# A transformer kernel: the layer norm after the mixing for images 0 to 45 on VectorE instead of ScalarE, and a newly computed order of instructions up to the first logits

## The chip, the cores and the metric

The kernel runs on one core of one Trainium2 chip. The metric is the device time of one execution in microseconds (us), the median of several. TensorE multiplies matrices into PSUM; VectorE, ScalarE and GpSimd work on SBUF (VectorE and ScalarE on PSUM too); SyncE issues the DMAs. Each engine runs its own instructions strictly in the order written, and semaphores tie the engines together.

## The reference

Float32 throughout. 64 images of 3x96x96 become 37 tokens each (36 patches and one class token) of 256 channels. One causal mixing layer with 8 heads of 64 follows, then a layer norm, then a soft mixture of 64 experts with 32 slots, and a second layer norm.

```python
h = tokens(x)                                    # (64, 37, 256)
xn  = h / |h| * sqrt(256) * gamma
q, k, v = split(xn @ W_qkv + b_qkv)
re, im = pairs(xn @ W_a + b_a)                   # a complex gate per token, head and channel
a = cumulative product over tokens of sigmoid(|re+i*im|) * exp(i*angle), real part
q, k = q * a, k / clip(a, 1e-10)
o = where(causal, q k^T, 0) @ v                  # no softmax
h = layernorm(h + o @ W_out + b_out)             # the normalisation that the change moves
logits = h @ phi_w^T + phi_b                     # (64*37, 2048): dispatch and combine
h = layernorm(h + experts(h, logits))
```

## The kernel before

All 2368 tokens stay in SBUF. The images are cut into four chunks, q = 0 to 3, of 10, 18, 18 and 18 images, and the tokens of each chunk into two halves h. The mixing itself works on 22 groups g of three images (111 tokens; group 3 has one image, 37 tokens). Chunk 0 holds groups 0 to 3, chunk 1 groups 4 to 9, chunk 2 groups 10 to 15, chunk 3 groups 16 to 21.

Nothing loops in the first stage, up to the first logits. Each engine has small functions, one or a few instructions each, and a long list of calls written out in a computed order, one list for ScalarE, one for VectorE and one for TensorE. GpSimd and SyncE run plain loops. What the text below speaks of:

- TensorE: `gate` (L1338), `query` (L1355), `values` (L1367, L1369), `scores` (L1380), `attended` (L1394), `out_product` (L1406, L1411), `turn_phi` (L1421), `turn_h1` (L1431), `logits` (L1446). A `query` uses one of two PSUM banks, and waits until `project` of two earlier has read it.
- VectorE: `gate_square`, `gate_sum` (L849), `phasor_im`, `phasor_re`, then the cumulative product, a chain of 36 steps per chunk: `scan_products` (L874) and `scan_sums` (L881), each step reading the one before. Then `inverse_clamp`, `inverse_rest` (L893), `inverse_step`, and `project` (L915), which multiplies a query or key tile by the gate. `mask_half` (L938) masks the scores. `out_stats` (L946, L949, L952) takes mean and variance of a group's mixing output from PSUM bank 7, `out_norm` (L958) normalises it.
- ScalarE: `gate_copy` (L602, two instructions), `gate_squares` (L611, L613), `gate_scale` (L633), `inverse_log` (L641), `inverse_exp` (L645), `norm_square` (L562), `token_order` (L578, two), `residual_bias` (L585), `value_copy`, `attended_copy`, and `out_shift` (L663), which normalises in place of `out_norm` for groups 0 to 15.
- GpSimd: `out_rstd`, the power -0.5 of the variance (L477), and for groups 0 to 15 also the product of minus mean and that power (L480), which `out_shift` takes as its bias.

Bank 7 is the only bank for a group's output: `out_product(g+1)` waits until group g is normalised. SyncE stores each normalised group, loads the logit weights once group 10 is normalised, and loads the first 13 tiles of the normalised tokens back once groups 0 to 15 are stored. `fold_phi` on VectorE waits for those weights; `turn_phi` on TensorE for `fold_phi` and for the last `project`, number 63. After the first logits every engine runs plain loops again.

Of the kernel before, what the change touches and what calls it, by code (L numbers as in the profile page):

```python
# [6 lines left out]
def vit_tower_kernel(nc, x, tok_w, tok_b, cls_token, pos_embed, gamma, w_qkv, b_qkv, w_a, b_a,  # L7
# [46 lines left out]
    with ctx:  # L54
# [36 lines left out]
        stat = [keep.take(5) for _ in range(2)]  # L91
# [165 lines left out]
        f_half, o_nb = sem("f_half"), sem("o_nb")  # L257
# [18 lines left out]

        def by_scalar(g):

            return g < FIRST[XQ - 1]
# [164 lines left out]
        def _(pool):  # L444
# [95 lines left out]
        def _(act):  # L540
# [180 lines left out]
            norm_square(0); patch_copy(1, 10); patch_copy(1, 11); patch_copy(2, 0); patch_copy(2, 1); norm_log(0)  # L721
            norm_exp(0); patch_copy(2, 2); patch_copy(2, 3); token_order(0)
            for u in range(4, 8):
                patch_copy(2, u)
            gate_copy(0, 0, 0); residual_bias(0, 0); residual_bias(0, 1); gate_copy(0, 0, 1); patch_copy(2, 8)
            norm_square(1); patch_copy(2, 9); patch_copy(2, 10); gate_copy(0, 0, 2); gate_copy(0, 0, 3)
            patch_copy(2, 11); gate_squares(0, 0); gate_copy(0, 1, 0); patch_copy(3, 0); patch_copy(3, 1)
            gate_log(0, 0); norm_log(1); gate_mag(0, 0); norm_exp(1); gate_exp(0, 0); patch_copy(3, 2)
            patch_copy(3, 3); gate_log1p(0, 0); gate_copy(0, 1, 1); gate_scale(0, 0); token_order(1); patch_copy(3, 4)
            patch_copy(3, 5); phasor_plane(0, 0); gate_copy(0, 1, 2); residual_bias(1, 0); residual_bias(1, 1)  # L730
            gate_copy(0, 1, 3); patch_copy(3, 6); patch_copy(3, 7); gate_squares(0, 1); gate_log(0, 1)
            patch_copy(3, 8); patch_copy(3, 9); gate_mag(0, 1); gate_exp(0, 1); gate_log1p(0, 1); patch_copy(3, 10)
            patch_copy(3, 11); gate_copy(1, 0, 0); gate_scale(0, 1); norm_square(2); phasor_plane(0, 1)
            gate_copy(1, 0, 1); gate_copy(1, 0, 2); inverse_log(0, 0); gate_copy(1, 0, 3); inverse_exp(0, 0)
            gate_squares(1, 0); gate_copy(1, 1, 0); gate_log(1, 0); gate_mag(1, 0); norm_log(2); gate_exp(1, 0)
            norm_exp(2); gate_log1p(1, 0); gate_copy(1, 1, 1); token_order(2); inverse_log(0, 1); gate_copy(1, 1, 2)
            inverse_exp(0, 1); gate_scale(1, 0); gate_copy(1, 1, 3); norm_square(3); gate_squares(1, 1)
            phasor_plane(1, 0); residual_bias(2, 0); gate_log(1, 1); residual_bias(2, 1); gate_mag(1, 1); norm_log(3)
            gate_exp(1, 1); norm_exp(3); gate_log1p(1, 1); gate_copy(2, 0, 0); gate_scale(1, 1); gate_copy(2, 0, 1)
            gate_copy(2, 0, 2); phasor_plane(1, 1); gate_copy(2, 0, 3); gate_squares(2, 0); gate_copy(2, 1, 0)  # L740
            token_order(3); residual_bias(3, 0); gate_copy(2, 1, 1); gate_log(2, 0); gate_copy(2, 1, 2)
            gate_mag(2, 0); gate_copy(2, 1, 3); inverse_log(1, 0); gate_exp(2, 0); value_copy(0); gate_log1p(2, 0)
            inverse_exp(1, 0); attended_copy(0); value_copy(1); gate_scale(2, 0); value_copy(2); value_copy(3)
            gate_squares(2, 1); attended_copy(1); residual_bias(3, 1); phasor_plane(2, 0); attended_copy(2)
            out_shift(0); gate_log(2, 1); gate_mag(2, 1); attended_copy(3); inverse_log(1, 1); gate_exp(2, 1)
            inverse_exp(1, 1); gate_log1p(2, 1); out_shift(1); gate_scale(2, 1); gate_copy(3, 0, 0)
            gate_copy(3, 0, 1); phasor_plane(2, 1); gate_copy(3, 0, 2); out_shift(2); gate_copy(3, 0, 3)
            gate_squares(3, 0); gate_copy(3, 1, 0); gate_copy(3, 1, 1); gate_log(3, 0); gate_copy(3, 1, 2)
            out_shift(3); gate_mag(3, 0); gate_copy(3, 1, 3); gate_exp(3, 0); inverse_log(2, 0); gate_log1p(3, 0)
# [11 lines left out]
            for j in range(3, 8):  # L761
                phi_copy(j)
# [29 lines left out]
        def _(dve):  # L792
# [315 lines left out]
            for t in range(1, 4):  # L1108
                scan(0, t)
            embed(2, 2); scan(0, 4); scan_products(0, 5); gate_square(0, 1); scan_sums(0, 5)  # L1110
            for t in range(6, 12):
                scan(0, t)
# [536 lines left out]
```

## Time and profile before

| | us |
|---|---|
| median of 3 runs | 855.84 (855.74 to 856.72) |
| the profiled execution's own time | 856.47 |
| its span | 854.8 |
| TensorE busy in the span | 816.5 |
| VectorE busy | 698.6 |
| ScalarE busy | 347.0 |
| GpSimd busy | 225.9 |

The span runs from the first to the last instruction, so 1.7 us of the execution lie around it. Shares of the whole span mix stages: the first stage ends at about 365 us, and only there does the change touch the order. "Busy" of TensorE counts modelled ends, so the ends of two neighbours overlap by a little; whether it waits is read from the idle time in brackets of a row, [idle time <- who ended it]. A duration of VectorE or ScalarE also reaches into the next instruction; what an instruction costs its queue is the distance from its start to the next one's start.

### The profile page before, as it was taken

Reading aid. Unit: us, or ns where it says so; the run is one execution under the profiler, and the core shown is the slowest. Engines: PE = TensorE matmul, PEld = TensorE weight load, DVE = VectorE, ACT = ScalarE, POOL = GpSimd, SP = SyncE. Lnnn points to the kernel's source line nnn. Section 1 sums busy time; section 2 is a strip of 40 time slices with the busy share of each in tenths; the row PEclk is TensorE's granted clock in tenths of the full one; section 3 lists DMA queues with packets and bytes.
Section 4 is the critical chain, followed back from the end, with each engine's and each line's share of the span. In section 5 each row is a group of like instructions: output and inputs, shape, how many; then the busy total and the mean of one; then the engine's idle time right before and its main releaser. Section 6 shows DMA issues by size and latency. Waiting matters only on the chain. (4 is left out here: it accounts for less than half of the span.)

```text
span 854.8 us, 11293 instructions
## 1 busy us (share of the span) xinstructions
PE 816.5 (96%) x4170; PEld 576.6 (67%) x4170; DVE 698.6 (82%) x1160; ACT 347.0 (41%) x530; POOL 225.9 (26%) x181
## 2 busy tenths in 40 slices
PE   6999989999999999989999998999989899999997
PEld 5887666566566667846666664655656488888886
DVE  1438989989999995478999978999998699989982
ACT  2468786845852322362222233333232422222221
POOL 4320000011002111122222222322315356556562
PEclk9999999999999999999999999999999999999999
DMA  6610020000000120325354621352526633433400
GB/s 195 173 57 1 1 99 1 1 12 6 3 12 12 35 91 17 102 70 188 132 173 132 151 85 50 114 181 99 173 102 218 229 124 120 158 111 119 158 13 23
DMA packets 46205, 79.93 MB, mean 94 GB/s; under 512 B 6329, under 2 KB 34503, under 8 KB 46151
## 3 DMA queue, kind: packets, MB, share of 16 engines
q1 hardware_dynamic: 46151, 79.21, 27.9%
q8 instruction: 34, 0.56, 0.3%
q14 instruction: 20, 0.16, 0.1%
HBM read 54.43 MB, written 24.77 MB: 93 GB/s over the span
## 5 line engine op out<-in xcount | busy, mean ns | idle before, releaser
L1446 PE MATMUL PS<-arena 128*128 128x512 f32 x304 | 142.2, 602 | 7.5 <-DVE arena L991 6.8
L1458 PE MATMUL PS<-arena 128*128 128x256 f32 x608 | 141.2, 382 | 0.0
L1499 PE MATMUL PS<-arena 128*128 128x256 f32 x608 | 137.7, 379 | 0.0
L1458 PEld LDWEIGHTS PS<-arena 128*128 128x128 f32 x608 | 114.1, 190 | 34.2 <-issue 20.4
L503 POOL TENSOR_TENSOR arena<-arena 128x1024 f32<-128x1024 f32 x38 | 72.4, 1906 | 206.9 <-DVE arena L998 206.9
L1499 PEld LDWEIGHTS PS<-arena 128*128 128x128 f32 x608 | 112.4, 190 | 14.7
L680 ACT ACTIVATE arena<-arena 128x1024 f32<-128x1024 f32 x38 | 40.2, 1057 | 168.3 <-DVE arena L984 168.3
L1446 PEld LDWEIGHTS PS<-arena 128*128 128x128 f32 x304 | 56.1, 190 | 61.1 <-issue 48.3
L714 ACT ACTIVATE arena<-PS 128x512 f32<-128x512 f32 x76 | 41.3, 595 | 131.0 <-PE PS L1490 131.0
L517 POOL TENSOR_TENSOR arena<-arena 128x1024 f32<-128x1024 f32 x38 | 90.4, 2401 | 11.1 <-DVE arena L1084 11.1
L477 POOL TENSOR_TENSOR arena<-arena 111x1 f32<-111x1 f32 (+1 forms) x22 | 15.7, 715 | 286.2 <-DVE arena L952 286.2
L1355 PE MATMUL PS<-arena 128*128 128x324 f32 (+3 forms) x256 | 73.5, 431 | 4.5 <-DVE arena L915 4.5
L1338 PE MATMUL PS<-arena 128*128 128x324 f32 (+3 forms) x256 | 69.2, 417 | 1.3 <-ACT arena L602 1.3
L973 DVE TENSOR_REDUCE arena<-PS 128x16 f32<-128x512 f32 x76 | 49.9, 668 | 23.3 <-PE PS L1446 23.1
L1077 DVE TENSOR_REDUCE arena<-arena 128x64 f32<-128x2048 f32 x17 | 63.8, 3754 | 0.9 <-DMA arena<-lg_scratch 0.9
L874 DVE TENSOR_TENSOR arena<-arena 128x288 f32<-128x288 f32 (+1 forms) x144 | 60.7, 421 | 4.1 <-ACT arena L637 1.1
L1355 PEld LDWEIGHTS PS<-arena 128*128 128x128 f32 x256 | 44.9, 193 | 26.1 <-DVE arena L915 7.5
L1338 PEld LDWEIGHTS PS<-arena 128*128 128x128 f32 x256 | 47.2, 195 | 19.6 <-ACT arena L602 3.2
L915 DVE SCALAR_TENSOR_TENSOR arena<-PS,arena 128x342 f32<-128x342 f32 (+3 forms) x64 | 45.9, 736 | 6.9 <-PE PS L1355 4.2
L1255 DVE TENSOR_SCALAR arena<-arena 128x256 f32<-128x256 f32 x19 | 40.4, 2128 | 13.5 <-POOL arena L521 13.5
L1308 PE MATMUL PS<-arena 128*128 128x324 f32 (+1 forms) x192 | 50.5, 413 | 0.6 <-ACT arena L555 0.6
L991 DVE TENSOR_TENSOR arena<-PS,arena 128x1024 f32<-128x1024 f32 x38 | 46.5, 1223 | 1.3
(138 smaller groups left out, 1238.9 us busy)
## 6 DMA issues: line engine op xcount, KB each, us to landing
lg_scratch<-arena SPq DMA_DIRECT2D x38, 512.0 KB, 3.0
arena<-lg_scratch SPq DMA_DIRECT2D x19, 1024.0 KB, 5.2
arena<-in_L_ffn_expert_w_dram SPq DMA_DIRECT2D x32, 512.0 KB, 5.3
arena<-in_x_dram SPq DMA_DIRECT2D x9, 648.0 KB
h_scratch<-arena SPq DMA_DIRECT2D x21, 111.0 KB
out_dram<-arena SPq DMA_DIRECT2D x18, 128.0 KB, 1.8
arena<-in_L_ffn_phi_w_dram SPq DMA_DIRECT2D x1, 2048.0 KB, 9.7
arena<-in_L_ffn_expert_b_dram SPq DMA_DIRECT2D x4, 512.0 KB, 6.6
```

The lines of the kernel that those rows point to most:

```text
L503: g_.tensor_tensor(dn[n % 2].rearrange("p (n s) -> p n s", s=SL), dl[n % 3].rearrange("p (n s) -> p n s", s=SL), ssum[n % 2].unsqueeze(2). ...
L517: g_.tensor_tensor(part, part, weight[t % 2][:, h].unsqueeze(1).to_broadcast([NP, HE, SL]), ALU.mult).then_inc(f_cn, 1)
L874: v.tensor_tensor(four, last, by, ALU.mult).then_inc(sc_step, 1)
L973: v.tensor_reduce(smx[:, s * part:(s + 1) * part], lg_of(n)[:, s * part:(s + 1) * part], AX.X, ALU.max).then_inc(m_max, 1)
L991: v.tensor_tensor(lgs[n % 2].rearrange("p (n s) -> p n s", s=SL), lg_of(n), mxn[:, half, t].unsqueeze(1).to_broadcast([NP, HE, SL]), ALU.s ...
L1077: v.tensor_reduce(part_sum[par], lc[t % LB].rearrange("p (h n s) -> p h s n", h=2, s=SL), AX.X, ALU.add).then_inc(f_sum, 1)
L1308: ins = t_.matmul(PS[:, 4 + j % 2, 0:n], tokWT[:, kc, e * NP:(e + 1) * NP], patchT(q)[:, kc, half * PH:(half + 1) * PH, :].rearrange("p w ...
L1338: ins = t_.matmul(PS[:, u % 2, 0:(t1 - t0) * b], wa[:, k, c * 2 * NP + p:(c + 1) * 2 * NP:2], half_of(q, k, h), start=k == 0, stop=k == KD ...
L1355: ins = t_.matmul(PS[:, 2 + u % 2, 0:(t1 - t0) * b], wqkv[:, k, at:at + NP], half_of(q, k, h), start=k == 0, stop=k == KD - 1)
L1446: ins = t_.matmul(bank, h1T[:, t, k], phiT[:, k, cols], start=k == 0, stop=k == KD - 1)
L1458: ins = t_.matmul(PS[:, 4 + b, (j % 2) * D:(j % 2 + 1) * D], dn[n % 2][:, j * NP:(j + 1) * NP], h1[:, t, :], start=False, stop=False, skip ...
L1499: ins = t_.matmul(PS[:, 6 + t % 2, 0:D], ct[t % 2][:, s], yt[:, s], start=s == 0, stop=s == SC - 1)
```

## The change

`out_shift`, the helper `by_scalar`, the semaphore `o_nb` and GpSimd's second instruction are gone. `out_norm`, the same VectorE instruction that groups 16 to 21 used already, now serves all 22 groups. `stat` loses its fifth column, so everything that lies behind it in SBUF moves down by two words. The three lists of calls are computed anew; after the first logits nothing is different.

```diff
-        stat = [keep.take(5) for _ in range(2)]
+        stat = [keep.take(4) for _ in range(2)]
...
-        def by_scalar(g):
-
-            return g < FIRST[XQ - 1]
...
                 g_.tensor_tensor(stat[g % 2][0:n, 3:4], stat[g % 2][0:n, 2:3], neghalf[0:n], ALU.pow).then_inc(o_rs, 1)
-                if by_scalar(g):
-                    pool.wait_ge(o_rs, g + 1)
-                    g_.tensor_scalar(stat[g % 2][0:n, 4:5], stat[g % 2][0:n, 0:1], stat[g % 2][0:n, 3:4], -1.0, ALU.mult, ALU.mult
-                                     ).then_inc(o_nb, 1)
...
-            def out_shift(g):
-                n = toks(g)
-                act.wait_ge(o_nb, g + 1)
-                need(act, d_hn[g % 2], 16 * (g // 2))
-                a.activation(hno[g % 2][0:n], PS[0:n, 7, 0:D], ACT.Identity, bias=stat[g % 2][0:n, 4:5], scale=stat[g % 2][0:n, 3:4]
-                             ).then_inc(o_h, 1)
...
-            gate_log1p(1, 0); gate_copy(1, 1, 1); token_order(2); inverse_log(0, 1); gate_copy(1, 1, 2)
-            inverse_exp(0, 1); gate_scale(1, 0); gate_copy(1, 1, 3); norm_square(3); gate_squares(1, 1)
+            gate_log1p(1, 0); gate_copy(1, 1, 2); inverse_log(0, 1); norm_square(3); gate_copy(1, 1, 3)
+            inverse_exp(0, 1); gate_squares(1, 1); gate_scale(1, 0); norm_log(3); gate_log(1, 1); phasor_plane(1, 0)
```

The lists hold the same calls otherwise. Line numbers of the changed kernel are smaller by 8 on ScalarE and by 17 on VectorE.

ScalarE, where chunk 0 ends. Before: `gate_copy(1,1,1)`, `token_order(2)`, `inverse_log(0,1)` (720 columns, L641), `gate_copy(1,1,2)`, `inverse_exp(0,1)` (L645), `gate_scale(1,0)`, `gate_copy(1,1,3)`, `norm_square(3)`.

```order
L602 ACTIVATE arena<-PS,arena 128x18x18 x2
L578 ACTIVATE arena<-arena 128x666 x2
L641 ACTIVATE arena<-arena 128x720
L602 ACTIVATE arena<-PS,arena 128x18x18 x2
L645 ACTIVATE arena<-arena 128x720
L633 ACTIVATE arena<-arena 128x1368
L602 ACTIVATE arena<-PS,arena 128x18x18 x2
L562 ACTIVATE arena<-arena 128x1332
```

Now, from `gate_copy(1,1,2)` on (L594 is `gate_copy`, L633 and L637 are the logarithm and the exponential, L554 is `norm_square`, L625 `gate_scale`):

```order
L594 ACTIVATE arena<-PS,arena 128x18x18 x2
L633 ACTIVATE arena<-arena 128x720
L554 ACTIVATE arena<-arena 128x1332
L594 ACTIVATE arena<-PS,arena 128x18x18 x2
L637 ACTIVATE arena<-arena 128x720
L603 ACTIVATE arena<-arena 128x1296
L605 ACTIVATE arena<-arena 128x1296
L625 ACTIVATE arena<-arena 128x1368
```

The logarithm now stands behind `gate_copy(1,1,2)`, and between it and its exponential lie `norm_square(3)` and `gate_copy(1,1,3)`.

ScalarE, in the middle of chunk 1, around `gate_scale(1,1)`. Before (L602 is `gate_copy` of chunk 2, L633 `gate_scale`):

```order
L602 ACTIVATE arena<-PS,arena 128x19x18 x2
L633 ACTIVATE arena<-arena 128x1296
L602 ACTIVATE arena<-PS,arena 128x19x18 x4
L637 ACTIVATE arena<-arena 128x1296
```

Now (L570 is `token_order(3)`, L577 `residual_bias(3, ...)`, L625 `gate_scale(1,1)`):

```order
L594 ACTIVATE arena<-PS,arena 128x19x18 x4
L570 ACTIVATE arena<-arena 128x666 x2
L594 ACTIVATE arena<-PS,arena 128x19x18 x2
L577 ACTIVATE arena<-arena 128x666 x2
L625 ACTIVATE arena<-arena 128x1296
```

`gate_scale(1,1)` now has two more `gate_copy` calls, `token_order(3)` and both `residual_bias(3, ...)` in front of it.

VectorE, early in chunk 3, around the statistics of group 7. Before (L874, L881: a step of the scan; L946, L949, L952: `out_stats`; L915: `project`):

```order
L874 TENSOR_TENSOR arena<-arena 128x288
L946 BN_STATS arena<-PS 111x6
L881 TENSOR_TENSOR arena<-arena 128x2x72
L949 BN_AGGR arena<-arena 111x2
L874 TENSOR_TENSOR arena<-arena 128x288
L952 TENSOR_SCALAR arena<-arena 111x1
L915 SCALAR_TENSOR_TENSOR arena<-PS,arena 128x18x18
L881 TENSOR_TENSOR arena<-arena 128x2x72
L915 SCALAR_TENSOR_TENSOR arena<-PS,arena 128x18x18
L874 TENSOR_TENSOR arena<-arena 128x288
```

Now (all of VectorE's lines are 17 smaller: L857, L864 the scan, L941 `out_norm(7)`):

```order
L857 TENSOR_TENSOR arena<-arena 128x288
L929 BN_STATS arena<-PS 111x6
L864 TENSOR_TENSOR arena<-arena 128x2x72
L932 BN_AGGR arena<-arena 111x2
L857 TENSOR_TENSOR arena<-arena 128x288
L935 TENSOR_SCALAR arena<-arena 111x1
L898 SCALAR_TENSOR_TENSOR arena<-PS,arena 128x18x18
L864 TENSOR_TENSOR arena<-arena 128x2x72
L941 TENSOR_SCALAR arena<-PS,arena 111x256
L857 TENSOR_TENSOR arena<-arena 128x288
```

The normalisation stands between the sums of one scan step and the products of the next, one `project` and one scan instruction after the last of the statistics.

## Rows read from the trace of the kernel before

**Rows 1.** Busy time by stretch: start:end, length, then each engine's busy us.

```profile
119.00:197.00 78.00, 72.90 (x375) 47.93 (x373) 73.46 (x149) 50.24 (x60) 2.20 (x4) 0.98 0.01 4
197.00:331.00 134.00, 133.19 (x794) 86.25 (x793) 122.72 (x260) 59.39 (x81) 17.86 (x26) 1.00 0.09 26
331.00:365.00 34.00, 33.60 (x317) 26.28 (x316) 14.03 (x35) 11.78 (x26) 3.55 (x7) 1.00 0.22 71
```

**Rows 2.** Waits of TensorE, 60 to 370 us: total, times, longest.

```profile
PE PS L1355 <- DVE arena L915: 4.5, 5, 1.7
```

**Rows 3.** Waits of TensorE, 197 to 360 us: its longest.

```profile
PE PS L1367 <- ACT arena L602: 0.6, 1, 0.6
```

**Rows 4.** Timeline of TensorE, 176 to 200 us: start, length, and idle time before.

```profile
184.03 6.26 PE L1355 MATMUL PS<-arena 128*128 128x324 f32 x16 [1.74 <-DVE arena L915]
...
196.05 1.39 PE L1355 MATMUL PS<-arena 128*128 128x342 f32 x4 [0.65 <-DVE arena L915]
```

**Rows 5.** Groups by line: count, busy us, mean ns, idle before.

```profile
L915 DVE SCALAR_TENSOR_TENSOR arena<-PS,arena 128x342 f32<-128x342 f32 (+3 forms) x64 | 45.9, 736 | 6.9 <-PE PS L1355 4.2 <-PE PS L1380 1.4
L663 ACT ACTIVATE arena<-PS,arena 111x256 f32<-111x256 f32 (+1 forms) x16 | 9.0, 560 | 41.2 <-POOL arena L480 41.2
L849 DVE SCALAR_TENSOR_TENSOR arena<-arena 128x1368 f32<-128x1368 f32 (+3 forms) x8 | 11.1, 1381 | 1.1 <-ACT arena L629 1.1
L958 DVE TENSOR_SCALAR arena<-PS,arena 111x256 f32<-111x256 f32 x6 | 3.3, 543 | 4.0 <-POOL arena L477 4.0
```

**Rows 6.** Timeline of VectorE, 340 to 346 us: one `out_norm`.

```profile
345.00 0.54 DVE L958 TENSOR_SCALAR arena<-PS,arena 111x256 f32<-111x256 f32 x1 [0.67 <-POOL arena L477]
345.46 1.14 DVE L938 TENSOR_TENSOR arena<-PS,arena 111x444 f32<-111x444 f32 x2
```

**Rows 7.** Timeline of VectorE, 283 to 286 us: scan steps, bare and filled.

```profile
283.04 0.45 DVE L874 TENSOR_TENSOR arena<-arena 128x288 f32<-128x288 f32 x1
283.52 0.31 DVE L881 TENSOR_TENSOR arena<-arena 128x144 f32<-128x144 f32 x1
283.87 0.46 DVE L874 TENSOR_TENSOR arena<-arena 128x288 f32<-128x288 f32 x1
284.24 0.87 DVE L889 TENSOR_SCALAR arena<-arena 128x1368 f32<-128x1368 f32 x1
285.02 0.30 DVE L881 TENSOR_TENSOR arena<-arena 128x144 f32<-128x144 f32 x1
285.24 1.14 DVE L938 TENSOR_TENSOR arena<-PS,arena 111x444 f32<-111x444 f32 x2
```

**Rows 8.** Timeline of ScalarE, 109 to 115 us: the end of chunk 0.

```profile
109.19 0.81 ACT L641 ACTIVATE arena<-arena 128x720 f32<-128x720 f32 x1
109.88 0.99 ACT L602 ACTIVATE arena<-PS,arena 128x324 f32<-128x324 f32 x2
110.74 0.81 ACT L645 ACTIVATE arena<-arena 128x720 f32<-128x720 f32 x1
...
113.49 1.33 ACT L562 ACTIVATE arena<-arena 128x1332 f32<-128x1332 f32 x1
```

**Rows 9.** Timeline of TensorE, 107 us: the product that `gate_copy(1,1,2)` reads.

```profile
107.11 2.34 PE L1338 MATMUL PS<-arena 128*128 128x324 f32 x8
```

**Rows 10.** Timeline of VectorE, 111 to 119 us: its two waits on ScalarE.

```profile
111.58 0.91 DVE L893 TENSOR_TENSOR arena<-arena 128x720 f32<-128x720 f32 x1 [1.46 <-ACT arena L645]
...
117.20 1.51 DVE L845 SCALAR_TENSOR_TENSOR arena<-arena 128x1296 f32<-128x1296 f32 x1 [0.78 <-ACT arena L613]
```

**Rows 11.** Timeline of ScalarE, 133 to 149 us: `gate_scale(1,1)`, `token_order(3)`, `residual_bias(3,0)`.

```profile
133.64 1.28 ACT L633 ACTIVATE arena<-arena 128x1296 f32<-128x1296 f32 x1 [0.52 <-DVE arena L849]
...
144.90 2.68 ACT L578 ACTIVATE arena<-arena 128x666 f32<-128x666 f32 x2
147.47 0.85 ACT L585 ACTIVATE arena<-arena 128x666 f32<-128x666 f32 x1
```

**Rows 12.** The page's DMA issues: KB and us from issue to landing.

```profile
arena<-in_L_ffn_phi_w_dram SPq DMA_DIRECT2D x1, 2048.0 KB, 9.7
```

More of the change, by code:

```diff
@@ L726, in _ @@
[L726 to L730, printed above, removed]
@@ L741, in _ @@
[L741 to L745, printed above, removed]
@@ L746, in _ @@
[L746 to L749, printed above, removed]
-            value_copy(4); value_copy(5); inverse_exp(2, 0); gate_scale(3, 0); value_copy(6); gate_squares(3, 1)
@@ L761, in _ @@
-            for j in range(3, 8):
+            gate_copy(0, 0, 0); patch_copy(2, 7); residual_bias(0, 0); residual_bias(0, 1); gate_copy(0, 0, 1)
+            patch_copy(2, 8); norm_square(1); patch_copy(2, 9); patch_copy(2, 10); gate_copy(0, 0, 2)
+            gate_copy(0, 0, 3); patch_copy(2, 11); gate_squares(0, 0); norm_log(1); gate_copy(0, 1, 0); norm_exp(1)
+            patch_copy(3, 0); patch_copy(3, 1); gate_log(0, 0); gate_mag(0, 0); gate_copy(0, 1, 1); gate_exp(0, 0)
+            patch_copy(3, 2); gate_log1p(0, 0); token_order(1); gate_copy(0, 1, 2); patch_copy(3, 3); gate_scale(0, 0)
@@ L1123, in _ @@
-            for t in range(32, 35):
+            embed(3, 3)
+            for t in range(34, 37):
                 scan(0, t)
-            scan_products(0, 35); embed(3, 2); scan_sums(0, 35); norm_refine(2); scan_products(0, 36)
-            norm_scale(2, 0); scan_sums(0, 36); norm_scale(2, 1); inverse_clamp(0, 1); embed(3, 3); gate_sum(1, 0)
-            inverse_rest(0, 1); inverse_step(0, 1); phasor_re(1, 0); phasor_im(1, 0); gate_square(1, 1)
-            scan_products(1, 1); norm_max(3); scan_sums(1, 1); project(0); scan_products(1, 2); project(1)
@@ L1156, in _ @@
-            for t in range(7, 14):
+            gate_sum(2, 0); scan(1, 24); scan(1, 25); scan_products(1, 26); inverse_rest(1, 0); scan_sums(1, 26)
+            masks(2); scan_products(1, 27); inverse_step(1, 0); scan_sums(1, 27); project(16); scan_products(1, 28)
+            project(17); scan_sums(1, 28); phasor_im(2, 0); scan_products(1, 29); phasor_re(2, 0); scan_sums(1, 29)
+            project(18); scan_products(1, 30); project(19); scan_sums(1, 30); out_stats(0, (0,)); scan_products(1, 31)
@@ L1157, in _ @@
+            scan_products(2, 8); out_norm(2); scan_sums(2, 8); mask_half(5, 0); scan_products(2, 9); mask_half(5, 1)
+            scan_sums(2, 9)
+            for t in range(10, 14):
                 scan(2, t)
-            scan_products(2, 14); masks(5); scan_sums(2, 14); gate_square(3, 0); scan_products(2, 15); out_stats(3)
-            scan_sums(2, 15)
+            scan_products(2, 14); gate_square(3, 0); scan_sums(2, 14); out_stats(3); scan(2, 15); out_norm(3)
             for t in range(16, 20):
@@ L1161, in _ @@
                 scan(2, t)
-            scan_products(2, 20); inverse_clamp(2, 0); scan_sums(2, 20)
-            for t in range(21, 26):
-                scan(2, t)
-            gate_sum(3, 0); scan(2, 26); scan_products(2, 27); inverse_rest(2, 0); phasor_re(3, 0); masks(6)
-            scan_sums(2, 27); phasor_im(3, 0); scan_products(2, 28); inverse_step(2, 0); scan_sums(2, 28); masks(7)
-            out_stats(4, (0,)); scan_products(2, 29); out_stats(4, (1,)); gate_square(3, 1); scan_sums(2, 29)
@@ L1199, in _ @@
[L1199 to L1201 removed]
+            scan_products(2, 20); inverse_clamp(2, 0); scan_sums(2, 20); scan(2, 21); scan_products(2, 22)
+            gate_sum(3, 0); scan_sums(2, 22); scan(2, 23); scan(2, 24); inverse_rest(2, 0); scan_products(2, 25)
@@ new lines, in _ @@
+            inverse_step(2, 0); gate_square(3, 1); scan_sums(2, 25); phasor_re(3, 0); scan_products(2, 26)
+            mask_half(6, 0); scan_sums(2, 26); mask_half(6, 1); scan_products(2, 27); phasor_im(3, 0)
+            scan_sums(2, 27); masks(7); scan_products(2, 28); out_stats(4, (0,)); scan_sums(2, 28); out_stats(4, (1,))
+            scan_products(2, 29); out_stats(4, (2,)); scan_sums(2, 29); scan_products(2, 30); masks(8)
+            scan_sums(2, 30); out_norm(4); scan_products(2, 31); gate_sum(3, 1); project(32); scan_sums(2, 31)
@@ L1202, in _ @@
+            for u in range(60, 64):
+                project(u)
+            out_stats(15); masks(16); out_norm(15); masks(17); masks(18); out_stats(16); out_norm(16); masks(19)
             out_stats(17); out_norm(17); masks(20); out_stats(18); out_norm(18); masks(21); out_stats(19)
```

270 lines of the change are left out of this document (133 added, 137 removed).

## The prediction

> **What bounds the kernel now.** I read the busy time by stretch first, then the waits of TensorE, then its timeline where it does wait. The first stage falls into three stretches, cut at 197 us, where TensorE has begun its last `query` before chunk 2's gates are complete, at 331 us, where VectorE has finished `project(63)`, and at 365 us, where the logits have begun. From 197 to 331 us TensorE is busy 133.19 of 134 us, and from 331 to 365 us 33.60 of 34; VectorE is busy 122.72 of the same 134 and only 14.03 of the 34 [rows 1]. "Busy" of TensorE carries modelled ends, so I checked it against its waits: behind 197 us the longest is 0.6 us [rows 3]. Its queue has no holes there, and the reader is to see in this that VectorE, 92% busy, is close behind but not the one that ends last. Before 197 us it is otherwise: of all of TensorE's waits between 60 and 370 us the largest group is `query` waiting for `project`, 4.5 us in 5 waits [rows 2], and the longest and the last of these are at 184.03 us (1.74 us) and at 196.05 us (0.65 us) [rows 4]. So the path runs along VectorE's queue, with ScalarE in its chains, up to `project(31)` at about 196 us, and from there along TensorE's queue to the end of the stage. Up to `scores(4)`, which follows that last wait, TensorE's list holds the same calls in both kernels; the total of its work up to the first logits is the same too. The sum is therefore: how much later VectorE finishes `project(31)`, plus the holes that come into TensorE's queue behind it. The chain behind the first logits is unchanged and moves with them one for one.
>
> **What the instructions cost.** Removed are 16 `out_shift` of 560 ns on ScalarE, in front of which ScalarE stood idle 41.2 us, waiting for GpSimd's product [rows 5]. These 41.2 us look like the prize, but ScalarE is busy only 59.39 of 134 us behind 197 us [rows 1], and TensorE has no hole there that these waits could have caused [rows 3]. I count them at nothing behind 197 us; if in fact they held `attended_copy` back, TensorE would show it as a wait, and it does not. GpSimd's second instruction per group goes too, again beside all else.
>
> Added are 16 `out_norm`. One takes 543 ns [rows 5] and costs its queue 345.46 - 345.00 = 0.46 us [rows 6]. In the trace they wait 0.67 us for GpSimd [rows 6], because nothing stands between statistics and normalisation; in the new order other work does, as in the third pair of order pieces, and I take no such wait. Two of them, groups 0 and 1, stand ahead of `project(31)`, 13 between it and `project(63)`, and the one of group 15 behind it, where VectorE has 20 us to spare.
>
> The Trainium skill (Perfetto Trace Analysis, Optimizing Scalar/DVE Operations) gives VectorE about 125 ns of access per instruction on PSUM and ScalarE about 51, which speaks against the move by 74 ns each, an estimate of 1.2 us over 16. The two durations here, 543 against 560 ns [rows 5], do not bear that out.
>
> What the order gives back: a scan step whose two instructions follow each other directly costs 283.52 - 283.04 = 0.48 us for the products and 283.87 - 283.52 = 0.35 us for the sums; with something else behind them they cost 284.24 - 283.87 = 0.37 and 285.24 - 285.02 = 0.22 us [rows 7]. Counting both lists of calls in chunks 2 and 3, products directly followed by their sums go from 34 to 18, sums directly followed by the next products from 34 to 22: 16 x 0.11 + 12 x 0.13 = 3.3 us. In chunks 0 and 1 the counts hardly differ (40 to 43, 44 to 42), so nothing is given back there.
>
> **Up to project(31).** Four terms.
>
> End of chunk 0. In the trace the logarithm starts at 109.19, the exponential at 110.74, and VectorE's `inverse_rest` waits 1.46 us for it until 111.58 [rows 8, 10]. Now `gate_copy(1,1,2)` must come first. It reads a product that ends at 107.11 + 2.34 = 109.45 [rows 9], so it can end at about 110.3 (0.86 us for the pair, 110.74 - 109.88). Logarithm 0.69, `norm_square(3)` 1.33 at most, the next `gate_copy` 0.86 and the exponential 0.81 follow [rows 8]; overlap and a copy that runs in two halves take about 0.7 off, and the exponential ends near 113.3, 1.7 us later than now. Bounds: 0.5 us, if VectorE's queue is itself later by a microsecond and covers it, and 2.5 us without the overlap. Against this the wait of 0.78 us before `gate_square(1,1)` [rows 10] goes, since ScalarE now does the squares directly behind. Net +0.9 (-0.3 to +2.5).
>
> `gate_scale(1,1)`. It started as soon as `gate_sum(1,1)` was done [rows 11]. Now behind the end of `norm_scale(3,1)` ScalarE still has to do `token_order(3)` 2.7, `gate_copy(2,0,2)` 0.9, two `residual_bias` of 0.85 and `gate_scale` itself 1.3, together 6.6 us [rows 8, 11]. VectorE does in that time three scan instructions and two half masks, about 2.0 us, and `gate_sum` 1.4 [rows 5, 7], and then five scan instructions, 0.48 + 0.35 + 0.48 + 0.35 + 0.37 = 2.0 us [rows 7]; then `phasor_im(1,1)` waits 6.6 - 3.4 - 2.0 = 1.2 us. Nothing else was between them before, so all behind it on VectorE, the scan of chunk 1, moves with it. I take +1.0 (0 to +2.5, if `token_order` starts late because of the TensorE products ahead of it).
>
> Contents of VectorE's queue: two `out_norm` +0.9; `gate_sum(2,1)` is moved behind `project(31)`, -1.4 [rows 5]; one scan step and the first instruction of `out_stats(2)` are moved ahead of it, about +0.9. Net +0.4.
>
> Waits won back. VectorE idled 78.00 - 73.46 = 4.5 us from 119 to 197 us [rows 1]. `out_norm(1)` stands in one of these waits, and `scores` and masks come in a kinder order. I take -1.0 (-3 to 0).
>
> Together +1.3, between about -3 and +5.
>
> **From project(31) to project(63).** VectorE gets 13 x 0.46 = 6.0 us, gets `gate_sum(2,1)` +1.4, loses the 0.9 that moved ahead, and gains 3.3: +3.2 us into 134 - 122.72 = 11.3 us of idle time [rows 1]. TensorE stays the fuller queue, but the cover shrinks to 8 us, and `project` and `query` hand two banks to and fro, so some of it will show. Lower bound 0; upper bound 6.0, every added `out_norm` in the open. I take +0.7, nearer to the lower end, because the hole that TensorE has in this stretch now is 0.6 us at most [rows 3].
>
> The loading of the logit weights, issued when group 10 is normalised, takes 9.7 us [rows 12]. Between `out_norm(10)` and the first `fold_phi` the new list has ten scan steps of at least 0.59 us, six `project` of 0.7, four half masks and more, over 14 us; I count it at nothing.
>
> **From project(63) to the logits.** `values(20)` now comes ahead of the last four `query`. That shortens this stretch by its 2 us and lengthens the one before by the same, since TensorE has no idle time in either [rows 1]. The two words by which SBUF moves I count at nothing.
>
> **Sum.** 856.47 + 1.3 + 0.7 = 858.5 for an execution like the profiled one. The median of the runs shown is 0.63 us below it, so I predict 857.9 us. Its own range, with the bounds added as independent terms, is 855 to 861.
>
> **Rivals.**
>
> No change (855.8 us). The first two terms are both waits that I put into VectorE's queue by walking it; if the queue arrives a microsecond later there, or ScalarE a microsecond earlier, both are nothing, and the waits won back cancel the 0.4. For it speaks that VectorE has 4.5 us of idle time in the stretch to absorb them; against it, that no cover is left exactly at these two places. Chance 0.26.
>
> Faster (about 853 us). The path before 197 us runs through VectorE's waits; the 3 us that I gave as the upper end of what is won back are most of the 4.5 us. ScalarE without `out_shift(0)` and `out_shift(1)` would have to be what holds up `gate_log(2,1)` and so `gate_sum(2,1)` today. From -0.2% on it decides the sign: it needs three of these waits gone and both new ones absent. Chance 0.20.
>
> VectorE becomes the bound behind 197 us (861 to 862 us). Then the +3.2 us, or up to 6.0, come on top of the +1.3, in place of 0.7. The mechanism is `project` late by one `out_norm` each time, so that `query` finds its bank taken. It decides once TensorE waits in this stretch more than 1 us in total. For it: 92% busy already. Against it: TensorE's 133.19 of 134. Chance 0.13.
> The Trainium skill (Perfetto Trace Analysis, Identifying the Most-Contended Engine) would side with this rival: it judges TensorE by its weight loads, here 86.25 of 134 us or 64%, and the others by occupancy, which makes VectorE with 92% the most contended engine. By it the time would be 861 or more; the rows of waits, where TensorE has no hole, speak against that rule here.
>
> **How the numbers follow.** Forecast, slower by about 2 us: 0.41. A measurement of this kernel tells a difference from none at about 0.2%, 1.7 us, that is below 854.1 or above 857.5. The forecast's own 0.41 lies partly inside: 0.32 above and 0.09 inside. With no change 0.26, some of it on either side (0.17 inside, 0.03 faster, 0.06 slower), faster 0.20 and the third rival 0.13: faster 0.23, same 0.26, slower 0.51. The range 853 to 862 leaves out the far ends of the second and third rival, under 2 in 10.
>
> **What would show it.** Right: a wait of about 3 us before `inverse_rest(0,1)` at 112 to 114 us in place of 1.46; a new wait of about 1 us on ScalarE's `gate_scale` before `phasor_im(1,1)`; `scores(4)` at about 198.7 in place of 196.05 + 1.39 = 197.4 [rows 4]; TensorE busy over 99% from there to the logits; the first logits 2 us later than before. Wrong: `scores(4)` at 197.5 or earlier, or waits of `query` on `project` that come to more than 1 us behind it. The forecast is wrong as a whole if the chain behind the first logits takes another time than now.

## The result, and the profile after

| | before | after |
|---|---|---|
| median, us | 857.49 (7 runs, 855.74 to 859.97) | 862.83 (7 runs, 858.78 to 865.94) |
| ratio, after to before | | 1.0047, 95% interval 1.0024 to 1.0070 |
| the profiled execution's own time | 856.47 | 859.04 |
| its span | 854.8 | 857.3 |
| VectorE / ScalarE / GpSimd busy | 698.6 / 347.0 / 225.9 | 703.3 / 339.3 / 219.8 |

The change made the kernel slower, by 0.5% in the timed runs and by 2.57 us between the two profiled executions. The forecast was 857.9 us, and 858.5 us for an execution like the profiled one. Each ratio in this document is an estimate over all runs of a comparison, with its interval, and not the quotient of the two medians; here that quotient would be 1.0062. The executions scatter more than either profile shows; that has a part of its own below.

First the busy time in the same stretches as in [rows 1]; the columns are the same, PE, PEld, DVE, ACT, POOL, clock.

```profile
119.00:197.00 78.00, 70.34 (x367) 46.38 (x365) 73.19 (x145) 47.86 (x56) 1.53 (x2) 0.98 0.01 4
197.00:331.00 134.00, 133.15 (x793) 86.77 (x793) 126.43 (x276) 54.90 (x69) 11.77 (x13) 1.00 0.08 26
331.00:365.00 34.00, 33.40 (x314) 26.59 (x313) 17.01 (x38) 10.45 (x21) 2.75 (x5) 1.00 0.23 71
```

Behind 197 us TensorE is as dense as before, though VectorE now carries 3.7 us more. From 119 to 197 us TensorE is busy 2.6 us less. The loss is there. The waits of TensorE from 60 to 370 us say who caused it (compare [rows 2]):

```profile
PE PS L1339 <- DVE arena L898: 4.6, 3, 2.3
PE PS L1364 <- DVE arena L921: 2.3, 2, 2.0
PE PS L1322 <- ACT arena L594: 1.7, 3, 1.3
PE PS L1351 <- ACT arena L594: 1.3, 2, 0.7
```

`scores` (L1364) waits for a mask (L921) where it did not wait before, and the longest wait of `query` for `project` has grown from 1.74 [rows 4] to 2.34 us. From 201 to 362 us the longest wait is 0.7 us, where it was 0.6 before [rows 3]:

```profile
PE PS L1351 <- ACT arena L594: 0.7, 1, 0.7
PE PS L1364 <- DVE arena L921: 0.3, 1, 0.3
```

TensorE's timeline, at scores(2), query(26) and scores(4):

```profile
149.77 0.45 PE L1364 MATMUL PS<-arena 64*111 64x111 f32 x4 [1.99 <-DVE arena L921]
...
188.77 0.54 PE L1339 MATMUL PS<-arena 128*128 128x324 f32 x1 [2.34 <-DVE arena L898]
...
200.86 1.03 PE L1364 MATMUL PS<-arena 64*111 64x111 f32 x16
```

`scores(4)` starts at 200.86 in place of 197.37, 3.5 us later, where the prediction had 1.3.

On ScalarE, the end of chunk 0 and the middle of chunk 1 (the rows that answer to [rows 8, 11]):

```profile
111.92 0.80 ACT L633 ACTIVATE arena<-arena 128x720 f32<-128x720 f32 x1
112.61 1.31 ACT L554 ACTIVATE arena<-arena 128x1332 f32<-128x1332 f32 x1
113.82 0.99 ACT L594 ACTIVATE arena<-PS,arena 128x324 f32<-128x324 f32 x2
114.68 0.81 ACT L637 ACTIVATE arena<-arena 128x720 f32<-128x720 f32 x1
...
138.58 2.69 ACT L570 ACTIVATE arena<-arena 128x666 f32<-128x666 f32 x2
141.14 1.00 ACT L594 ACTIVATE arena<-PS,arena 128x342 f32<-128x342 f32 x2
142.00 1.62 ACT L577 ACTIVATE arena<-arena 128x666 f32<-128x666 f32 x2
143.48 1.31 ACT L625 ACTIVATE arena<-arena 128x1296 f32<-128x1296 f32 x1
```

and the two waits that they cause on VectorE, before `inverse_rest(0,1)` and `phasor_im(1,1)` (compare [rows 10]):

```profile
115.52 0.91 DVE L876 TENSOR_TENSOR arena<-arena 128x720 f32<-128x720 f32 x1 [2.71 <-ACT arena L637]
...
144.82 1.51 DVE L836 TENSOR_TENSOR arena<-arena 128x1296 f32<-128x1296 f32 x1 [1.01 <-ACT arena L625]
```

Both named waits came, with the sizes that the prediction gave them, 2.71 for "about 3 us" and 1.01 for "about 1 us". The first came about differently than it was worked out: the logarithm starts at 111.92 us, where the prediction's steps put it at about 110.3, and VectorE itself arrives at this wait 2.7 us later than before (115.52 - 2.71 = 112.81 for 111.58 - 1.46 = 110.12).

### The profile page after: what moved, and what is told of

Read it like the earlier page. It is cut to its first block and busy times, and to the rows that moved or that the text cites. A ratio compares the mean times of both kernels' runs of the same rounds, so it can differ in the third digit from the quotient of the medians.

```text
span 857.3 us, 11277 instructions
## 1 busy us (share of the span) xinstructions
PE 816.8 (95%) x4170; PEld 578.0 (67%) x4170; DVE 703.3 (82%) x1176; ACT 339.3 (40%) x514; POOL 219.8 (26%) x165
## 5 line engine op out<-in xcount | busy, mean ns | idle before, releaser
L857 DVE TENSOR_TENSOR arena<-arena 128x288 f32<-128x288 f32 (+1 forms) x144 | 60.9, 423 | 2.6
```

What stands on the lines that cost most here:

```text
L857: v.tensor_tensor(four, last, by, ALU.mult).then_inc(sc_step, 1)
```

## The experiments

Each trace was cut at the same four calls of TensorE, so that a kernel's loss has a place. The table holds lengths in us, worked out from the starts of `embed(0,0)`, `query(0)`, `scores(4)`, `logits(0,0)` and the end of the span. "Fall at 185" and "fall at 520" say whether TensorE's granted clock fell to 0.5 there (a fall that begins between 183 and 194 us, or between 519 and 528 us).

| kernel | embed to query(0) | to scores(4) | to the logits | to the end | fall at 185 | at 520 |
|---|---|---|---|---|---|---|
| before | 99.8 | 79.5 | 165.9 | 491.5 | yes | no |
| after | 100.6 | 82.2 | 165.5 | 490.9 | yes | no |
| after, again (e11) | 100.6 | 82.2 | 165.6 | 490.9 | yes | no |
| e1 norm only | 100.5 | 80.5 | 166.4 | 491.7 | yes | no |
| e2 order only | 100.5 | 81.9 | 166.2 | 491.6 | yes | no |
| e3 front of before | 100.3 | 79.1 | 165.5 | 494.3 | no | yes |
| e5 norm twice | 100.8 | 81.3 | 169.5 | 490.8 | no | no |
| e4a exp direct | 100.7 | 82.5 | 165.5 | 494.9 | no, at 123 | yes |
| e4b scale early | 100.7 | 82.5 | 165.5 | 490.6 | yes | no |
| e6 layout | 99.5 | 83.0 | 165.5 | 493.2 | no, at 149 | yes |
| e8 two on ScalarE | 100.1 | 79.6 | 165.5 | 493.1 | yes | yes |
| e9 repaired | 101.7 | 82.0 | 165.5 | 495.1 | yes | yes |
| e7 start of before | 104.1 | 81.3 | 165.5 | 495.2 | no, at 112 | yes |
| e10 both | 105.3 | 81.8 | 165.5 | 493.9 | yes | yes |

The third stretch is the steadiest: every kernel with the new order and single norms on VectorE shows 165.5 or 165.6.

**e1, the normalisation alone.** The lists of before; `out_shift` taken out of ScalarE's, `out_norm` put into VectorE's; `stat` and GpSimd as in after.

```diff
-            ... attended_copy(2); out_shift(0); gate_log(2, 1) ...      (ScalarE)
+            ... attended_copy(2); gate_log(2, 1) ...
+            ... out_stats(0); two calls; out_norm(0) ...                (VectorE, groups 0 to 15)
```

> The order of before in all three lists; only out_norm instead of out_shift for groups 0 to 15, each two calls behind the group's last statistics on VectorE. Theory A (the loss of the changed kernel, +2.5 us in the profiled executions, lies in the new order up to scores(4), and the normalisation itself is covered): within 0.7 us of before, scores(4) within 0.5 us of 197.4, TensorE's waits behind it still under 1 us in total. Rival B (the 7.4 us of work added to VectorE are what is paid): scores(4) as before, but TensorE waits for project behind it and the time is 2 us or more above before, since nothing in this list takes the work back.

Measured: 858.75 us (12 runs) against 857.27 (29 runs), ratio 1.0018 (1.0003 to 1.0033). `scores(4)` comes 1.0 us later than in before, counted from `query(0)`, and the next stretch is 0.5 us longer. So theory A was too kind and rival B too dear: 16 norms, 16 x 0.46 = 7.4 us on VectorE, cost 1.5 us in this trace, and two thirds of that come up to `scores(4)`, where two norms stand on VectorE's path.

**e2, the order alone.** The lists of after; `out_norm` of groups 0 to 15 taken out of VectorE's, `out_shift` put back on ScalarE at the call during which `out_norm` ran.

```diff
-            ... out_norm(0) ...                                         (VectorE)
+            ... attended_copy(2); out_shift(0); gate_log(2, 1) ...      (ScalarE)
```

> The new order of all lists, but out_shift on ScalarE and GpSimd's second instruction as in before; VectorE has no out_norm for groups 0 to 15. Theory A: as slow as the changed kernel, 2 to 3.5 us above before, with scores(4) at about 200.5 (the two out_norm ahead of it are 0.9 us at most). Rival B: the loss goes with the norms, within 0.7 us of before.

Measured: 860.52 us (12 runs) against 857.27, ratio 1.0035 (1.0016 to 1.0055). `query(0)` to `scores(4)` takes 81.9 us, 2.4 more than in before and only 0.3 less than in after. The order alone brings nearly all of the loss; rival B is out.

**e3, the front of before.** `out_norm` as in after; the lists of before up to `project(31)`, `query(32)` and `gate_scale(2,1)`, those of after behind.

> out_norm as in the changed kernel; the lists of before up to project(31), query(32) and gate_scale(2,1) (out_norm(0) and out_norm(1) put in two calls behind their statistics), the new lists behind them. Theory A: the front's loss of 3.5 us at scores(4) is gone (197.4 to 198.3), and behind it the new order keeps the 0.4 us that it gave back: the time is 0 to 1 us below before. Rival B: 1 us or more above before.

Measured: 860.03 us (12 runs), ratio 1.0013 (0.9994 to 1.0032). Up to `project(31)` its lists are those of e1, so the two traces show what the fall of the clock at 185 us costs. Behind the same wait the same 16 matmuls, two calls of `query`, take 6.30 us in e1, with the fall, and 4.90 in e3, without it:

```profile
186.07 6.30 PE L1342 MATMUL PS<-arena 128*128 128x324 f32 x16 [1.74 <-DVE arena L896]
```

```profile
186.51 4.90 PE L1341 MATMUL PS<-arena 128*128 128x324 f32 x16 [1.74 <-DVE arena L896]
```

These 1.4 us are the whole difference between 80.5 and 79.1. So of the 2.8 us that after lost between `query(0)` and `scores(4)`, e3 takes back 1.7; the other 1.0, that of the two norms, is still there and is hidden in 79.1 by the missing fall. The stretch behind keeps the new order's 165.5. The first logits come 0.8 us sooner than in before, counted from `query(0)`; with the fall they would come 0.6 us later. Behind the logits, where its code is that of before, this execution took 2.8 us longer, with two falls of the clock more (at 374 and 520 us) and a longer one at 626 us. So it is confirmed that most of the front's loss lies in its order; "0 to 1 us below before" is not what the runs gave.

**e5, the norm twice.**

```diff
+                if 3 <= g <= 14:
+                    v.tensor_scalar(hno[g % 2][0:n], PS[0:n, 7, 0:D], stat[g % 2][0:n, 0:1], stat[g % 2][0:n, 3:4],
+                                    ALU.subtract, ALU.mult).then_inc(o_n1, 1)
+                    dve.wait_ge(o_n1, g - 2)
```

> The changed kernel, but out_norm of groups 3 to 14 is done twice, one after the other, so VectorE gets 12 x 0.46 = 5.5 us more work behind scores(4), and some more for the wait of the second on the first. Theory A (VectorE has cover of some 8 us there): less than 1.5 us above the changed kernel. Rival B (VectorE's queue is on the path there): the 5.5 us or more come out in full.

Measured: 867.23 us (6 runs), ratio to before 1.0101 (1.0074 to 1.0127). One addition costs VectorE 244.15 - 243.57 = 0.58 us in its timeline:

```profile
243.57 0.54 DVE L942 TENSOR_SCALAR arena<-PS,arena 111x256 f32<-111x256 f32 x1
244.15 0.55 DVE L945 TENSOR_SCALAR arena<-PS,arena 111x256 f32<-111x256 f32 x1
```

12 x 0.58 = 7.0 us were added, and the stretch from `scores(4)` to the logits grew by 169.5 - 165.5 = 4.0 us. Some 3 us were covered. Both expectations were wrong in size, A in kind too: the 7.6 us that VectorE idles in after from 197 to 331 us are not 7.6 us of cover for norms at these places. TensorE's waits from 200 to 366 us show where the rest comes out:

```profile
PE PS L1394 <- DVE arena L945: 1.5, 3, 0.7
PE PS L1343 <- DVE arena L898: 0.9, 2, 0.6
PE PS L1355 <- ACT arena L594: 0.7, 1, 0.7
PE PS L1368 <- DVE arena L921: 0.5, 2, 0.3
```

The largest is `out_product` (L1394) waiting for the norm itself (L945), since bank 7 is single. The third rival of the prediction is a few microseconds of VectorE work away from coming true.

**e4a, the exponential directly behind the logarithm.** ScalarE, one call moved.

```diff
-            inverse_log(0, 1); norm_square(3); gate_copy(1, 1, 3); inverse_exp(0, 1); gate_squares(1, 1)
+            inverse_log(0, 1); inverse_exp(0, 1); norm_square(3); gate_copy(1, 1, 3); gate_squares(1, 1)
```

> The changed kernel with one call moved back on ScalarE: inverse_exp(0,1) right behind inverse_log(0,1), ahead of norm_square(3) and gate_copy(1,1,3). Theory A (the wait of 2.7 us before inverse_rest(0,1) is a step of the path): that wait falls to under 1 us, and scores(0) and scores(4) come 1 to 2 us earlier than in the changed kernel (134.5, 200.9). Rival B (between query(0) and scores(4) the path runs through TensorE's own list and the masks, so VectorE has slack here): the wait falls, but scores(4) moves by less than 0.5 us.

Measured: 864.77 us (6 runs), ratio 1.0073 (1.0047 to 1.0099), no gain. VectorE's waits from 100 to 205 us:

```profile
DVE arena L801 <- PE PS L1306: 2.9, 1, 2.9
DVE arena L895 <- PE PS L1340: 2.4, 5, 0.7
DVE arena L833 <- ACT arena L625: 1.0, 1, 1.0
DVE arena L873 <- ACT arena L637: 0.8, 1, 0.8
```

The wait for the exponential fell from 2.7 to 0.8 us as meant, and one call later `norm_max(3)` (L801) waits 2.9 us for TensorE's `norm_sum(3)`, which needs `norm_square(3)`, the call that was pushed back.

**e4b, the scale early.**

```diff
-            token_order(3); gate_copy(2, 0, 2); residual_bias(3, 0); residual_bias(3, 1); gate_scale(1, 1)
+            token_order(3); gate_scale(1, 1); gate_copy(2, 0, 2); residual_bias(3, 0); residual_bias(3, 1)
```

> The changed kernel with one call moved on ScalarE: gate_scale(1,1) right behind token_order(3), ahead of gate_copy(2,0,2) and both residual_bias(3,...). Theory A (VectorE's new wait of 1.0 us before phasor_im(1,1) is a step of the path, and so is TensorE's new wait of 2.0 us for the mask behind it): the first wait goes, the second falls to 1.0 us, and scores(4) is 1 us earlier than 200.9. Rival B: both waits change, scores(4) moves by less than 0.5 us.

Measured: 861.40 us (10 runs), ratio 1.0036 (1.0018 to 1.0054); `scores(4)` not moved (82.5). VectorE's wait before `phasor_im(1,1)` went, and TensorE's 2.0 us for the mask became 2.0 us for `gate_copy`:

```profile
PE PS L1340 <- DVE arena L895: 4.8, 4, 2.3
PE PS L1323 <- ACT arena L594: 3.9, 3, 2.0
```

**e9, all repairs together.** On top of e4a: `norm_sum(3)` behind `gate(2,0,0)`, as in before, and `norm_max(3)` behind `phasor_im(1,0)`, still earlier than in before, `gate_scale(1,1)` behind `gate_copy(2,0,2)`, both `residual_bias(3,...)` behind `gate_copy(2,1,0)`, the mask of group 1 ahead of `phasor_re(1,1)`.

```diff
-            phasor_re(1, 1); scan_products(1, 13); mask_half(1, 0); ...                        (VectorE)
+            mask_half(1, 0); mask_half(1, 1); phasor_re(1, 1); scan_products(1, 13); ...
-            norm_sum(3); gate(2, 0, 0)                                                         (TensorE)
+            gate(2, 0, 0); norm_sum(3)
```

> The changed kernel with four repairs at once, none of which may bring its wait back elsewhere: inverse_exp(0,1) right behind inverse_log(0,1); norm_sum(3) on TensorE behind gate(2,0,0) and norm_max(3) on VectorE behind phasor_im(1,0), as in before; gate_scale(1,1) behind gate_copy(2,0,2) with both residual_bias(3,...) moved behind gate_copy(2,1,0); both mask halves of group 1 ahead of phasor_re(1,1). Theory A (single repairs failed because each wait came back one call later): the waits before inverse_rest(0,1) 0.8 us or less, before phasor_im(1,1) and scores(2) under 0.5 us; from the first embed to project(31) 178.7 us in place of 181.6, and the time 2 to 3 us below the changed kernel. Theory C (the contents and the start set it): waits gone, but less than 1 us gained.

Measured: 864.25 us (6 runs), ratio 1.0074 (1.0047 to 1.0101). The waits that the repairs aimed at are gone or small (0.8 us before `inverse_rest(0,1)`), and again one stands in their place, on VectorE before `gate_square(1,1)`, which needs ScalarE's `gate_squares(1,1)`:

```profile
DVE arena L825 <- ACT arena L605: 2.7, 1, 2.7
DVE arena L895 <- PE PS L1340: 2.6, 4, 0.8
DVE arena L873 <- ACT arena L637: 0.8, 1, 0.8
```

From `embed(0,0)` to `project(31)` e9 takes 182.5 us, where 178.7 were expected and after takes 181.6. The likely reason is in one row for each kernel, the busy time from 107 to 119.8 us, of before and then of after:

```profile
107.00:119.80 12.80, 11.03 (x42) 7.24 (x40) 10.53 (x13) 12.80 (x15) 0.00 (x0) 1.00 0.45 164
```

```profile
107.00:119.80 12.80, 11.50 (x45) 7.87 (x43) 9.67 (x19) 12.80 (x17) 0.00 (x0) 1.00 0.45 164
```

ScalarE (fourth) is busy 12.80 of 12.80 us in both. At the end of chunk 0 it is full, and in e4a and e9 moving its calls only chose who waits. Theory A in its simple form, that these waits are steps one can take away, fell with e4a, e4b and e9.

**e7, the start of before, and e10, e7 with the repairs.**

> The lists of before up to embed(3,3) on VectorE, gate_log1p(1,0) on ScalarE and gate(1,1,2) on TensorE (about 107 us), the new lists behind; out_norm as in the changed kernel. Counted from the first embed to project(31) on VectorE, before takes 177.7 us and the changed kernel 181.6. Theory C (the start's order costs half of it, by VectorE's waits before 107 us): 179.5 or less, and scores(4) 2 us or more below the changed kernel's, counted likewise. Theory A (the loss lies between 107 and 197 us): 181 to 182.

> The start of experiment 7 and the repairs of experiment 9 together, norms on VectorE. If both theories hold in part, this is as fast as before up to project(31) plus the 1 us of two norms (178.7 us from the first embed), gives back 0.4 us behind scores(4), and takes within 1 us of before's time. If it is 2 us or more above before, the loss is in neither.

Measured: 866.21 us (ratio 1.0107, 1.0082 to 1.0132) and 865.30 us (1.0093, 1.0072 to 1.0114), 6 runs each. The seam that I cut at 107 us is itself bad: both `residual_bias(2,...)`, which before does only behind `gate_squares(1,1)`, land ahead of `gate_copy(1,1,2)` and the logarithm, with `token_order(2)` just before them, and VectorE waits 7.6 us for the exponential in e7, 5.8 in e10. VectorE's two largest groups of waits in e7:

```profile
DVE arena L874 <- ACT arena L637: 7.6, 1, 7.6
DVE arena L896 <- PE PS L1341: 1.2, 3, 0.6
```

Neither run says anything of the start's order: from `embed(0,0)` to `project(31)` they take 184.3 and 186.0 us, more than either theory had. They show only that a poor order around this place is dear: `query(0)` comes 3.5 us later in e7 than in after (104.1 for 100.6), in an execution with a fall of the clock at 112 us.

**e6, the layout.** After with the unused fifth column.

```diff
-        stat = [keep.take(4) for _ in range(2)]
+        stat = [keep.take(5) for _ in range(2)]
```

> The changed kernel with the fifth, unused column of stat put back, so that everything in SBUF lies where it lay before. Theory A (two words of layout are worth nothing, as the prediction has it): within 0.7 us of the changed kernel. Rival B (the layout sets what the profiled execution does not show): as fast as before, or at least 1.5 us below the changed kernel.

Measured: 863.28 us (6 runs) beside 862.83 and 862.57 of the changed kernel in its two comparisons. Its six runs lie between 860.5 and 865.6, so a microsecond would not be seen in them; in its trace the first logits come 0.3 us sooner than in after's, counted from `embed(0,0)` (348.0 for 348.3). The two words are worth nothing that can be seen.

**e8, two norms left on ScalarE.** As e3, but `out_shift(0)` and `out_shift(1)` kept.

```diff
         def by_scalar(g):
-            return g < FIRST[XQ - 1]
+            return g < 2
```

> The lists of before up to project(31), query(32) and gate_scale(2,1), with out_shift(0) and out_shift(1) left on ScalarE; behind them the new lists, with out_norm for groups 2 to 15. Theory A (the front loses by its order and by the 1.05 us that the two norms cost in experiment 1; the new order behind gives back 0.4 to 0.8 us): scores(4) as in before, the first logits 0.4 to 0.8 us earlier than in before, counted from query(0), and the time 0.3 to 1 us below before. Rival B (VectorE is too full behind scores(4) for 13 norms in any order): the first logits 0.5 us or more later than in before.

Measured: 858.17 us (12 runs) against 857.73 (25 runs), ratio 0.9995 (0.9977 to 1.0012). The stretches are as expected (79.6, then 165.5), but 0.4 us is below what a comparison of this kernel resolves. It beats the changed kernel; that it beats before is not shown.

**e11, the changed kernel again.**

> The changed kernel once more, unchanged, so that the others of this call are compared with it on the same chip. Expected 2.5 to 5 us above before. Theory D (executions differ by falls of TensorE's clock, one of them behind TensorE's wait of 2.59 us at 520 us, which some executions have and some have not): the executions fall into two groups about 4 us apart, and the profiled one, if it has the fall at 520 us, takes 2.5 to 4 us more behind the first logits than 491 us. Rival: one group, no such relation.

Measured: 862.57 us (8 runs) against 856.55 (13 runs), ratio 1.0059 (1.0038 to 1.0080), the first comparison confirmed. Its profiled execution is one without the fall at 520 us, and its last stretch is the 490.9 of the first.

**The falls of the clock.** In each of the 14 traces TensorE waits 2.59 us (2.58 in one) for VectorE between 519 and 528 us, in code that the change doesn't touch. The matmul behind that wait, in after and then in e6:

```profile
522.05 0.70 PE L1430 MATMUL PS<-arena 128*128 128x512 f32 x1 [2.59 <-DVE arena L974]
```

```profile
521.97 1.22 PE L1430 MATMUL PS<-arena 128*128 128x512 f32 x1 [2.59 <-DVE arena L974]
```

and the three microseconds from 522 us, after and e6; the clock is the third number from the end:

```profile
522.00:525.00 3.00, 2.95 (x8) 1.43 (x9) 2.87 (x8) 1.21 (x2) 0.92 (x1) 1.00 0.38 147
```

```profile
522.00:525.00 3.00, 3.00 (x4) 1.15 (x4) 2.90 (x8) 1.15 (x2) 1.00 (x1) 0.50 0.41 160
```

The same wait to 0.01 us, and the clock behind it stays at 2.4 GHz in one execution and falls to 1.2 GHz in the other. Of the 14 traces in the table, the seven without this fall have a last stretch of 490.6 to 491.7 us, the seven with it 493.1 to 495.2, part of it from further falls that came with it. That is the scatter of the times too. All 74 runs of before lie in two groups: 43 around 856.3 us, 31 around 859.9. Of the 15 runs of after, 5 lie around 860.0 and 10 around 863.1 (where I cut between the groups is my choice; those of after are less clearly apart). The mean granted clock of each run bears the groups out: of the 67 runs of before that have one on record, it is 0.995 in the middle of the 39 lower ones (0.987 to 0.998) and 0.986 in the middle of the 28 upper ones (0.984 to 0.992). Group against group the change costs 3.2 to 3.7 us; between the medians of all (857.5 and 862.8) it is 5.3, because more runs of after are in the upper group. Whether a later arrival at 520 us makes the fall likelier, or 10 of 15 against 31 of 74 is chance, is open: before has executions in both groups itself, and e8's trace has the fall although it comes to that matmul only 1 us later than before's trace (520.08 for 519.11).

## Why the prediction was right, and where its sum was not

**The number.** The forecast was slower by 2.1 us, 0.24% of the 855.84 us that it started from; the measured change is 0.47% (0.24 to 0.70). On those 855.84 us this gives 859.9 us, inside the stated 853 to 862; the median of after's own runs, 862.83, lies 0.8 us above that range.

**What bounds.** Right. The path was taken to run along VectorE's queue with ScalarE's chains up to `project(31)`, and along TensorE's behind. After `scores(4)` the longest wait is 0.7 us; all of the loss lies ahead of it. The third rival (VectorE the bound behind 197 us) did not occur, so the rule of the Trainium skill (Perfetto Trace Analysis, Identifying the Most-Contended Engine), by which VectorE's occupancy makes it the bound, is not borne out: VectorE rose to 126.43 of 134 us, 94%, and TensorE still had no wait above 0.7 us. e5 shows that it comes near.

**Up to project(31), +1.3.** This is the term that was mis-sized: `project(31)` came 3.9 us later (195.74 to 199.61), `scores(4)` 3.5. Against the four parts, with VectorE's idle time added up in each stretch:

- End of chunk 0, +0.9 predicted: VectorE's waits there grew from 1.46 + 0.78 to 2.71 us, +0.5. The place and the cause of the wait are right and the size is inside its bounds, but partly by luck: the exponential started at 114.68 in place of 110.74 us, 3.9 us later where 1.7 was worked out, and VectorE was 2.7 us later too.
- `gate_scale(1,1)`, +1.0 predicted: 1.01 measured.
- Contents of the queue, +0.4: two norms cost 1.0 us in e1 and 0.3 in the new order (e2 against after). That is at most 0.6 us from the 0.4.
- Waits won back, -1.0 predicted: this failed. From 122 us to `project(31)` VectorE idles 2.93 us in place of 2.23; with the 1.01 before `phasor_im(1,1)` taken off, 0.3 is won back. `project(26)` waits less (0.2 for 1.3), but `project(20)` and `project(23)` wait 1.0 us that they didn't.
- Not in the sum at all: the order before 107 us. VectorE idles 2.4 us more from `embed(0,0)` to 60 us and 0.4 more from 60 to 106. Part of this is the execution: e1 and e8, which have before's order there, idle 1.3 and 2.0 us more up to 60 us than the trace I started from. Counted from `embed(0,0)` to `project(31)`, before's order takes 177.7 and 178.1 us (before, e8), the new one 181.6, 181.6 and 181.3 (after, e11, e6) and 181.1 without norms (e2): 3.0 to 3.4 us for the order.

How these belong together can be read from the same stretches, though no run moved the calls in question by themselves, so it is a reading and not shown. Ahead of `project(0)` VectorE waits 3.2 us more and comes only 1.06 us later (119.97 to 121.03), because `phasor_re(1,0)` and the first scan step of chunk 1, 2.2 us of work, have moved behind it. They are paid between `project(0)` and `project(31)`, where there is no idle time to take them: that stretch grew by 2.8 us. I had counted the calls up to `project(31)` as one set, for which such a move is nothing, and so saw no loss in an order that idles early and works late. Which calls of the new order cost the 3 us stays open: bringing back the front of before removes them (e3, e8), the single repairs do not. TensorE's new wait of 1.99 us for the mask was not foreseen either; e9 took it away and its stretch from `query(0)` to `scores(4)` is 0.2 us shorter than after's, so it seems to lie beside VectorE's lateness and not on top.

**From project(31) to project(63), +0.7.** Measured -0.4 from `scores(4)` to the logits, on TensorE (165.9 to 165.5); VectorE's way from `project(31)` to `project(63)` grew by 1.1 us beside it (134.3 to 135.4). The norms do show in the old order (+0.5, e1), and in the new order they do not. That scan steps filled with other work pay for them fits this, but is not shown: the new order with `out_shift` and no norms (e2) takes 166.2 us there, 0.3 more than before, so the 0.4 us come from order and norms together, and no run tells why. The "cover" of 8 us, however, was wrong: e5 found 3.

**Layout, values(20), the loading of the logit weights**, each at nothing: e6 finds nothing for the first, as far as its runs resolve; the other two are borne out by the 165.5 us, not tested alone.

**The sum and the time.** 858.5 us was given for an execution like the profiled one, and it took 859.04. That these are only 0.6 us apart is luck: three errors partly cancel (2.2 us too little up to `scores(4)`, 1.1 too much behind it, and 0.5 us that after gave back behind the first logits, where I had it move one for one). The other 4.4 us between 857.9 and 862.83 are a matter of executions: the three runs of before from which I took the median all fell into the lower group, and the median of 74 is 1.7 us higher; the rest is that the change costs 3.2 to 3.7 us group against group in place of 2.6 between the two profiles, and that more runs of after are in the upper group. The prediction had read one trace and priced no fall of the clock at all.

## What to carry to other kernels

Count an order by where the bounding engine idles, not by what its list holds: work moved from ahead of a wait to behind it can cost its full length once the wait stays (here, as I read it, 2.2 us of work and 2.8 us of loss). Where one queue is full (ScalarE, 12.80 of 12.80 us), reordering it moved the wait to another reader; less work on it or an earlier start would be the next thing to try, which no run here did. Before two traces are compared, see where each had its clock fall: 1.4 us of it hid the cost of two norms in e3. Idle time summed over a stretch is an upper end of its cover, not the cover: here 3 us of 7.6, in part because a single-buffered result (one PSUM bank for all groups) ties each late norm to the next product (1.5 us in e5).

## What the runs showed of the hardware that was not expected

- The same wait of TensorE, 2.59 us, is followed by the full clock in some executions and by half of it in others, as above; the traces with that fall are some 2 to 4 us longer behind the logits, part of it from other falls.
- The fall at 185 to 194 us, behind the wait of `query(26)`, is missing in e5 after the same wait of 2.34 us, and `query(0)` to `scores(4)` is 0.9 us shorter (81.3 for 82.2):

```profile
188.64 1.63 PE L1343 MATMUL PS<-arena 128*128 128x324 f32 x5 [2.34 <-DVE arena L898]
```

```profile
184.00:197.00 13.00, 9.75 (x57) 6.99 (x56) 12.65 (x26) 7.56 (x7) 0.77 (x1) 1.00 0.06 19
```
- TensorE's clock also fell to half from 11 to 22 us in the executions of e1 and e3, and not in that of before, with the same order of calls there; `embed(0,0)` to `query(0)` took 0.5 to 0.6 us longer (0.3 us in e8, which has that order too and not that fall).
